# Spreading the additions of gathered expert rows over two places of each step and alternating them between two token tiles

### What does this kernel compute?

```python
xn = _layernorm(x, axis=-1)
x = x + attention(xn, w_q, b_q, w_k, b_k, w_v, b_v, w_o, b_o) + ffn(xn, ...)

# attention: 2 x 512 tokens, 16 heads of 128
weights = softmax(q k^T / sqrt(128) - 1e10 * (1 - mask))
attn    = (weights @ v) @ w_o + b_o

# ffn: 4 of 60 experts per token, hidden size 176, and a shared expert of 704
weights, sel = jax.lax.top_k(softmax(x @ gate_w.T), 4)
for e in experts:
    acc = acc + cw[:, e] * ((silu(x @ w1_e.T) * (x @ w3_e.T)) @ w2_e.T)
```

### What was edited?

The 32 additions are no longer done four to a token tile in one go. They are numbered so that tiles 2m and 2m+1 alternate, and each step from 26 to 31 takes some behind the keys' low part and some behind the values' low part (`ADDED_AT`: step 26 none and four, 27 to 29 three and three, 30 three and four, 31 three and none). Each still waits for the previous addition of the same token tile. The gather of tile 7 moves from step 30 to step 29, and the waits of the gathers and of the stores are counted by the new numbers.

```diff
-FETCHED_AT = {25: (0, 1), 26: (2, 3), 27: (4,), 28: (5,), 29: (6,), 30: (7,)}
+FETCHED_AT = {25: (0, 1), 26: (2, 3), 27: (4,), 28: (5,), 29: (6, 7)}
...
-COMBINED_AT = {26: (0, 1), 27: (2, 3), 28: (4,), 29: (5,), 30: (6,), 31: (7,)}
+ADDED_AT = {26: (0, 4), 27: (3, 3), 28: (3, 3), 29: (3, 3), 30: (3, 4), 31: (3, 0)}
...
+def added_with(t, j):
+
+    return 8 * (t // 2) + 2 * j + t % 2 + 1
...
                     if t >= SETS:
-                        pool.wait_ge(combined, TOPK * (t - SETS) + j + 1)
+                        pool.wait_ge(combined, added_with(t - SETS, j))
...
-            def combine(t, units):
+            def add_rows(first, count, units):
 
                 dve.wait_ge(a_acc, 2 * units)
-                for j in range(TOPK):
+                for k in range(first, first + count):
+                    t, j = 2 * (k // 8) + k % 2, k % 8 // 2
+                    dve.wait_ge(fetched[t % SETS], 16 * TOPK * (t // SETS + 1))
                     if j:
-                        dve.wait_ge(combined, TOPK * t + j)
-                    else:
-                        dve.wait_ge(fetched[t % SETS], 16 * TOPK * (t // SETS + 1))
+                        dve.wait_ge(combined, added_with(t, j - 1))
                     dve.scalar_tensor_tensor(out=acc[:, t, :], in0=got[:, t % SETS, j, :], scalar=top[:, t, j:j + 1], in1=acc[:, t, :],
                                              op0=ALU.mult, op1=ALU.add).then_inc(combined, 1)
...
                 if following:
                     low_with_bias(u + 1, j1, 0)
-                if isinstance(u, int) and u in COMBINED_AT:
-                    combine(COMBINED_AT[u][0], u - 1)
                 hidden(n, s)
                 if following:
                     low_with_bias(u + 1, j1, 1)
+                if isinstance(u, int) and u in ADDED_AT:
+                    add_rows(added_before(u), ADDED_AT[u][0], u - 1)
...
                 elif now:
+                    if isinstance(u, int) and u in ADDED_AT:
+                        add_rows(added_before(u, True), ADDED_AT[u][1], u)
                     attended(u)
                 hidden_low(n, s + 3)
                 tokens_low(n, s + 5)
-                if isinstance(u, int):
-                    for t in COMBINED_AT.get(u, ())[1:]:
-                        combine(t, u)
```

More of the change, by code:

```diff
@@ L118, in round_of, with added_before @@
     return 2 * n + s // RING
-def combined_before(u):
+def added_with(t, j):
+    return 8 * (t // 2) + 2 * j + t % 2 + 1
+def added_before(u, behind_keys=False):
     if not isinstance(u, int):
         return 0
-    return sum(len(ts) for step, ts in COMBINED_AT.items() if step < u) + (1 if u in COMBINED_AT else 0)
+    return sum(sum(counts) for step, counts in ADDED_AT.items() if step < u) + (ADDED_AT.get(u, (0,))[0] if behind_keys else 0)
 def in_mixed(u):
@@ L413, in _ @@
             for t in range(TT):
-                sp.wait_ge(combined, TOPK * (t + 1))
+                sp.wait_ge(combined, added_with(t, TOPK - 1))
                 sp.wait_ge(a_acc, 2 * (UNITS - 2) if t < QT else 2 * UNITS - 1 + (t - QT) // 2)
@@ L1347, in add_output @@
                         dve.wait_ge(bias_add, TT)
-                    if combined_before(u + 1):
-                        dve.wait_ge(combined, TOPK * combined_before(u + 1))
+                    if isinstance(u, int) and added_before(u + 1, True):
+                        dve.wait_ge(combined, added_before(u + 1, True))
                 dve.wait_ge(a_out, 2 * u + 1 + g)
```

### Where does the old version spend its time?

How to read it: one execution, slowest core, us unless ns; L and a number is a source line. 1 busy time by engine, 2 the same in 40 slices (tenths; PEclk the granted TensorE clock), 3 DMA queues, 4 the chain that set the end, 5 groups by cost and what they waited for, 6 DMA issues and landing times.

```text
span 659.9 us, 14086 instructions
## 1 busy us (share of the span) xinstructions
PE 617.2 (94%) x4104; PEld 553.7 (84%) x4104; DVE 480.3 (73%) x1206; ACT 423.1 (64%) x1054; POOL 426.8 (65%) x463
## 2 busy tenths in 40 slices
PE   7699887999999999999999999999999999988895
PEld 4478776899999998999999899999999999877774
DVE  6359666577787777778777777777787877678885
ACT  3532334677777877777787777788777776444432
POOL 3570576886669766687767866787766874386500
PEclk9989999799999999999999999999999999989998
DMA  4799942667665676666666666556666402322201
GB/s 171 224 360 342 337 162 100 222 202 216 195 210 171 190 217 196 188 206 192 190 204 187 194 204 209 184 170 210 204 197 203 141 17 66 97 79 73 57 21 52
DMA packets 77630, 116.46 MB, mean 176 GB/s; under 512 B 6856, under 2 KB 48776, under 8 KB 77576
## 3 DMA queue, kind: packets, MB, share of 16 engines
q1 hardware_dynamic: 74504, 107.42, 51.9%
q0 software_dynamic: 3072, 8.39, 4.0%
HBM read 86.69 MB, written 29.10 MB: 175 GB/s over the span
## 4 chain that ended last, share of the span: by engine, by line
PE 60%; DVE 13%; SPq 9%; issue 5%; POOL 5%; ACT 4%; DMA 2%; DVEq 0%; ACTq 0%
PE bank L569 49%; DVE probT_r L1316 5%; SPq L357 5%; POOL x_slots L507 5%; PE bank L805 3%; SPq L325 2%; DVE acc L1367 2%; PE bank L795 2%; ACT probT_r L984 2%; DMA x_slots<-zeros 2%; DVE hT_r L1394 1%; PE bank L702 1%; PE bank L796 1%; PE bank L785 1%; PE bank L784 1%
## 5 line engine op out<-in xcount | busy, mean ns | idle before, releaser
L519 POOL TENSOR_TENSOR wup_r<-wup,wup_r 128x704 fp32r<-128x704 f32 x91 | 155.0, 1703 | 88.7 <-ACT wup_r L1030 88.7
L569 PE MATMUL bank<-wup_r,xT_r 128*128 128x352 f32 x546 | 106.2, 330 | 0.0
L569 PE MATMUL bank<-xnT_r,wqk_r 128*128 128x512 f32 x384 | 102.7, 403 | 3.6 <-DVE v_r L1309 1.5
L569 PEld LDWEIGHTS bank<-wup_r,xT_r 128*128 128x128 f32 x546 | 88.0, 189 | 2.1
L569 PEld LDWEIGHTS bank<-xnT_r,wqk_r 128*128 128x128 f32 x384 | 68.6, 188 | 18.8 <-issue 5.8
L526 POOL TENSOR_TENSOR wdn_lo<-wdn,wdn_r 128x256 fp32r<-128x256 f32 x91 | 67.3, 739 | 26.0 <-ACT wdn_r L1038 23.2
L569 PE MATMUL bank<-kT_r,qT_r 128*128 128x256 f32 (+2 forms) x384 | 80.2, 337 | 1.2 <-DVE probT_r L1316 1.2
L965 ACT ACTIVATE prob<-bank,nmaxs 128x128 f32<-128x128 f32 (+3 forms) x128 | 66.6, 525 | 15.7 <-DVE nmaxs L1304 15.3
L1030 ACT ACTIVATE wup_r<-wup 128x704 fp32r<-128x704 f32 x91 | 72.7, 799 | 4.3 <-issue 4.3
L569 PE MATMUL bank<-probT_r,v_r 128*128 128x256 f32 (+2 forms) x390 | 72.6, 326 | 1.4 <-DVE probT_r L1316 1.4
L529 POOL TENSOR_TENSOR wdn_r<-wdn,wdn_r 64x256 fp32r<-64x256 f32 x91 | 66.7, 732 | 0.0
(11 more groups left out here) (159 smaller groups left out, 1375.7 us busy)
## 6 DMA issues: line engine op xcount, KB each, us to landing
wup<-w_up SPq DMA_DIRECT2D x91, 352.0 KB, 3.4
wdn<-w_down SPq DMA_DIRECT2D x91, 256.0 KB, 3.3
x_t<-x_slots SPq DMA_DIRECT2D x45, 256.0 KB, 2.8
y_slots<-y_sb SPq DMA_DIRECT2D x45, 256.0 KB, 2.6
x_slots<-zeros SPq DMA_DIRECT2D x11, 768.0 KB, 8.0
wqk_in<-w_qk SPq DMA_DIRECT2D x16, 257.0 KB, 3.3
x_slots<-zeros SPq DMA_DIRECT2D x5, 640.0 KB, 8.1
wv_in<-w_v SPq DMA_DIRECT2D x8, 256.0 KB, 3.7
```

Of the source, the lines that this page charges most:

```text
L519: pool.tensor_tensor(wup_r[:, LO, s % SPLITS, :], wup[:, s % RING, :], value(wup_r[:, HI, s % SPLITS, :]), ALU.subtract).then_inc(e_up, 1)
L569: ins = pe.matmul(out_, stationary(a), moving(b), start=first and m == 0, stop=last and m == 2)
```

### How fast was the old version?

| | |
|---|---|
| time, median of 3 runs | 659.15 us (657.2 to 660.63) |
| profiled execution, its own time | 661.69 us |
| its span | 659.9 us, granted clock 0.983 |
| TensorE busy | 617.2 us (94%) |
| VectorE busy | 480.3 us (73%) |
| ScalarE busy | 423.1 us (64%) |
| GpSimd busy | 426.8 us (65%) |

### What was expected?

In the last six steps TensorE's next piece of attention was taken to set the end, waiting for the keys' low part. 6.2 - 1.4 - 1.4 = 3.4 us gained, about 655.7 us, range 653.0 to 658.8.

### What happened to the run time?

Change in run time: -0.67%.

The kernel after takes 654.78 us (median of 5 runs, 654.65 to 656.59) against 658.44 (median of 5): ratio 0.9933, 95% interval 0.991 to 0.9956, 3.66 us faster. The profiled execution's span is 652.9 us, against 659.9 before. Of these 7.0 us 2.35 lie ahead of step 26, where nothing is changed; executions of the kernel before alone range from 657.2 to 661.69 us with the profiled one, and so only what happens from step 26 on is read from the two traces.

What follows compares the result with a forecast made beforehand.

Steps and rivals of the forecast that it cites:

- 6.2 us of waits for the keys: TensorE in the last six steps: moving all additions behind the keys' low part ends these five waits, gaining 6.2 us.
- additions behind the keys give back 0.35 us a step: Steps 27 to 30: three additions ahead of weights, accumulation and maxima make accumulation and exponentials level or 0.35 us late, 1.4 us.
- the second places: Behind the values: three additions nearly free in VectorE's 1.34 us idle; four push the key projection 0.7 us, steps 26 and 30, 1.4 us.
- strongest way to the other side: VectorE's chain behind the three additions paces every step; steps 27 to 30 each grow 0.9 us, spending step 26's gain: about 660 us.
- Alternation, left to the range as another microsecond: Additions on VectorE: alternating tiles, none waits for the one just before; could give another microsecond, not in the sum.
- Step 26: Gains most, having no additions behind the keys now; its four before took 3.23 us; about 5 of 6.2 us lie in 26 to 28.

Runs made afterwards that it cites:

- the spreading alone: Kernel after, but first groups back between the query's and keys' low part and additions one token tile at a time: 653.13 us, ratio 0.9892 to the kernel before.
- the counts alone: Kernel after, but first groups between query and keys, one token tile at a time, second groups at the step's end: 660.15 us, ratio 1.0001 to before.

### Why was the prediction right in its number and wrong in its main reason?

**The time.** The forecast was 655.7 us, 3.4 us gained; measured were 654.78 us and a ratio of 0.9933 (0.991 to 0.9956), 3.66 us gained.

**Main cause.** The gain comes from spreading the additions: none ahead of the keys in step 26, then three and three to a step, with the second three in front of the attended rows' low part, where VectorE idled 1.34 us waiting for ScalarE in the kernel before. With these counts and this second place alone, the first group left between the query's and the keys' low part and one token tile at a time, the kernel took 653.13 us, ratio 0.9892 (0.986 to 0.9923): no less gain than the whole change. With the same counts and the second group left behind the attended rows it took 660.15 us, 1.0001 (0.9987 to 1.0016): no gain. That second kernel keeps the shorter step 26 (11.54 us for 15.05) and loses it elsewhere. Of the 7.0 us between the two, their traces show 5.3: the three steady steps (28 to 30) differ by 1.8 us, step 27 by 3.3, of which a lower granted clock makes an estimate of 1.7 us, and the end by 1.8, where seven additions come to stand in a row. That the clock fell because of the late second groups is not shown. Which part of the gain the new counts and which the second place would give by itself stays open, as the second place was not tried at the old counts.

**The step that failed: 6.2 us of waits for the keys, credited to moving all additions behind them.** The waits go, but the move is not what it takes, and it is no gain. In the kernel of 653.13 us, where nothing was moved behind the keys, TensorE waited 0.6 us for them. With the first groups put back between query and keys, all else as after, it waited 0.2 us, the kernel took 651.03 us, 0.9885 (0.9858 to 0.9912), and steps 27 to 30 were 3.2 us shorter in sum. With the place behind the keys alone, in the old counts and order, it took 663.02 us, 1.0052 (1.0035 to 1.0069), and the 6.2 us of waits for the keys had turned into 7.1 us for the accumulation. Two things were overlooked. Once the group is small, ScalarE has the keys' high part only 1.33 us behind the query's low part, and three alternating additions (1.26 us) fit in there; in front of the keys they are nearly free. Behind the keys they stand on a chain of weights, accumulation, maxima, exponentials and attended rows, which then ends each step.

**The term that was mis-sized: additions behind the keys give back 0.35 us a step, 1.4 in all.** Against the kernel before, TensorE waits 2.2 us for the accumulation, where it waited none, and 1.2 us more for the attended rows: 3.4 us, where this term and the one for the second places had 2.8 together. Against the same small groups in front of the keys, the place costs 0.56 to 1.12 us a step, 3.2 in all. The prediction's strongest way to the other side, 660 us with each of steps 27 to 30 grown by 0.9, is nearly what the new place does alone: steps 27, 29 and 30 took 1.0, 1.0 and 1.3 us longer than before, step 28 the same. In the whole change step 29 is level with before and step 30 is 0.35 us longer.

**The second places.** That three additions behind the values are nearly free was right: 0.42 us of idle time is left behind them, and 0.15 when the first three are back between query and keys. That four push the key projection by 0.7 us, twice, was mis-sized: behind step 26 the projection's wait grew from 0.20 to 0.35 us, as four alternating additions take 1.66 us and not 2.04, and behind step 30 nothing was pushed (TensorE waits 2.40 us there, 2.41 before). One token tile at a time the first of them waits 0.93 us, as forecast.

**Alternation, left to the range as another microsecond.** With it undone alone, the five steps 26 to 30 took 1.6 us more and the kernel 656.68 us, 0.9958 (0.9941 to 0.9974); done alone it gave 657.42 us, 0.9967 (0.9946 to 0.9987), some 2 us. It gave somewhat more than the microsecond.

**Step 26.** It gained most, 3.43 us, as forecast, but not for the wait alone. In the profiled execution an estimate of 1.5 us of it is clock, which the prediction did not have: output and scores took 4.59 us there before, at a granted clock of 0.63, and 3.06 us in step 27 at 1.00. Another 1.2 us is that the four additions took 3.23 us there and 2.04 elsewhere, two of them slowed beside GpSimd (last section). That execution of the kernel before took 661.69 us, 3.25 above the median, so a usual one may lose less there; no trace shows one.

So the sum came out right by luck, by terms that cancel: a place that costs where it was thought to gain, and a spreading that gains more than it was credited with.

### What carries over to other kernels?

Put filler work where its engine already waits for a slower neighbour, and size each piece to that gap (three additions of 0.42 us into 1.33 us), instead of moving it behind the wait that the profile lists: a wait that vanishes there can come back one instruction later on the same engine. Before crediting a removed wait, follow the chain from the new place to the end of the step. When a change has several parts, undo each alone: here one part gave back some two fifths of what the others gained (0.48 of 1.15%).

### What did the runs show of the hardware that was not expected?

**Additions beside GpSimd.** The first two additions of step 26 before took up to 1.38 us, with a median of 0.49 for all 32; after, the longest of all 32 took 0.51. The chain before has the two slow ones, and GpSimd's timeline the operations that run beside them (start us, us):

```profile
581.74 0.78 DVE acc L1367
582.54 1.40 DVE acc L1367
```

```profile
581.62 0.61 POOL L466 CAST wqk_r<-wqk_in 128x512 fp32r<-128x512 f32 x1
582.31 1.34 POOL L468 TENSOR_TENSOR wqk_r<-wqk_in,wqk_r 128x512 fp32r<-128x512 f32 x1
```

Each addition starts behind GpSimd's cast or subtraction and ends 0.29 us behind its end. After, step 26 has its additions at another time: four times 0.41 us for 3.23 us before. With the new place alone the longest addition took 1.13 us, with alternation alone 1.50, with the spreading alone 1.13. The Trainium skill, "SBUF — State Buffer", section "Who interferes with whom", says that a VectorE instruction with two inputs in SBUF contends with a GpSimd instruction that reads SBUF. The same page of the Trainium skill, section "Summary: rules for kernel authors", adds that the second one to issue is blocked until the first finishes. These rows agree with both (the inputs of the addition, `got` and `acc`, are in SBUF).

**An addition that waits for the one just before it** costs 0.5 us or more: four of one token tile took 2.04 us before, where each has one semaphore wait, and 2.24 us in the numbering of one token tile at a time, where all but a tile's first have two. One that waits for the last but one costs 0.41 (four in 1.66 us), with as many waits and counts as in the 2.24.

**The clock.** Windows of the kernel before, in steps 26 and 27 (length, busy us of PE, PEld, DVE, ACT and POOL, granted clock, DMA share, GB/s):

```profile
580.45:585.69 5.24, 3.45 (x23) 2.93 (x23) 4.51 (x7) 2.53 (x5) 4.70 (x6) 1.00 0.08 22
585.69:590.28 4.59, 4.59 (x22) 3.81 (x22) 4.18 (x11) 0.00 (x0) 3.37 (x5) 0.63 0.36 106
595.50:600.72 5.22, 3.62 (x22) 2.94 (x22) 5.01 (x11) 2.51 (x5) 3.97 (x4) 1.00 0.27 75
600.72:603.78 3.06, 3.06 (x21) 2.54 (x22) 3.06 (x9) 0.00 (x0) 1.71 (x3) 1.00 0.18 48
```

Behind a stretch with 3.45 of 5.24 us busy and a wait of 1.79 us the granted clock fell to 0.63, so that part of it ran at 1.2 instead of 2.4 GHz; behind a like one, 3.62 of 5.22 us busy and a wait of 1.60 us, it stayed at 1.00. It fell also behind waits of 0.76 and 1.37 us (0.68 in the next 5.30 us, the kernel with the counts alone). What tells the cases apart no run here shows, but the fall makes a removed wait of that size worth up to 1.5 us more than the wait itself.
